# The last superchunk of an attention and ffn layer: read-out turned by TensorE, x added by GpSimd, order and stores changed

**Profile.** One profiled execution on the slowest core, in us unless ns is written; L12 is line 12 of the kernel. 1 busy time (PEld: TensorE's weight loads), 2 busy tenths in 40 slices (PEclk: granted clock), 3 DMA queues, 4 the chain that ended last, 5 costly groups with the idle time before them and its releaser, 6 DMA issues.

```text
span 963.0 us, 19912 instructions; the slowest of 8 cores (956.9 to 963.0 us)
## 1 busy us (share of the span) xinstructions
PE 921.6 (96%) x6916; PEld 612.0 (64%) x6916; DVE 581.7 (60%) x1295; ACT 398.8 (41%) x859; POOL 149.9 (16%) x142
## 2 busy tenths in 40 slices
PE   2899769999999999999999999999999999999997
PEld 1666446667675766767576676756657675666763
DVE  3612577556584765658476465846657575665763
ACT  1345323535254452534436253443624344352642
POOL 2201220120202111020211202021120201112010
PEclk9899889999999999999999999999999999999999
DMA  9999945251535425252441536244143523413334
GB/s 172 155 165 163 167 80 143 60 136 37 143 59 93 102 46 140 47 144 45 110 100 37 138 59 141 47 97 113 35 133 66 142 46 80 129 34 89 67 69 118
DMA packets 130530, 95.01 MB, mean 99 GB/s; under 512 B 105584, under 2 KB 110960, under 8 KB 130432
## 3 DMA queue, kind: packets, MB, share of 16 engines
q1 hardware_dynamic: 115424, 61.76, 25.7%
q0 software_dynamic: 15008, 31.98, 21.1%
HBM read 68.53 MB, written 16.81 MB: 89 GB/s over the span
## 4 chain that ended last, share of the span: by engine, by line
PE 85%; DMA 6%; issue 5%; DVE 2%; POOL 1%; SPq 0%; DVEq 0%; ACT 0%; POOLq 0%; ACTq 0%
PE pD L439 42%; PE pD L427 31%; DMA wvt_sb<-wvt 3%; PE pL L493 3%; DMA t_r<-x 2%; PE pO L608 2%; PE pO L611 1%; PE pA L517 1%; PE pO L567 1%; DMA oT<-o_bf 1%; PE pL L545 1%; PE pA L592 1%; PE pO L560 1%; PE pT L579 1%; DVE o_bf L925 1%
## 5 line engine op out<-in xcount | busy, mean ns | idle before, releaser
L439 PE MATMUL pD<-wo_sb,oT 128*128 128x512 bf16 x512 | 120.2, 389 | 9.7 <-DMA oT<-o_bf 9.5
L427 PE MATMUL pD<-xnT,wq_sb 128*128 128x256 bf16 x1024 | 123.8, 279 | 5.9 <-DMA wq_sb<-wq 4.6
L439 PE MATMUL pD<-wvt_sb,kact 128*128 128x512 bf16 x512 | 119.7, 383 | 3.6 <-DVE wvt_sb L1039 3.6
L427 PE MATMUL pD<-xnT,wk_sb 128*128 128x256 bf16 x1024 | 116.9, 273 | 0.0
L427 PEld LDWEIGHTS pD<-xnT,wq_sb 128*128 128x128 bf16 x1024 | 101.9, 100 | 23.0 <-issue 6.4
L439 PE MATMUL pD<-wv_sb,xnT 128*128 128x512 bf16 x512 | 115.4, 379 | 0.0
L427 PE MATMUL pD<-xk,wkt_sb 128*128 128x256 bf16 x960 | 112.2, 273 | 0.0
L427 PEld LDWEIGHTS pD<-xnT,wk_sb 128*128 128x128 bf16 x1024 | 100.1, 98 | 11.6
L439 PE MATMUL pD<-wrt_sb,xr 128*128 128x512 bf16 x480 | 106.4, 379 | 0.0
L375 POOL TENSOR_TENSOR kact<-krelu 128x512 bf16<-128x512 bf16 x64 | 67.0, 1047 | 210.0 <-ACT krelu L1272 210.0
L427 PEld LDWEIGHTS pD<-xk,wkt_sb 128*128 128x128 bf16 x960 | 91.5, 98 | 12.8 <-issue 3.0
(11 more groups left out here) (140 smaller groups left out, 1189.1 us busy)
## 6 DMA issues: line engine op xcount, KB each, us to landing
F<-x POOLq DMA_DIRECT2D x30, 512.0 KB, 6.1
out<-F SPq DMA_DIRECT2D x30, 512.0 KB, 4.8
xb<-x SPq DMA_DIRECT2D x28, 512.0 KB, 5.5
lbc<-lamrow SPq DMA_DIRECT2D x16, 256.0 KB, 3.8
wq_sb<-wq POOLq DMA_DIRECT2D x2, 1024.0 KB, 22.1
wk_sb<-wk POOLq DMA_DIRECT2D x1, 2048.0 KB, 27.1
wrt_sb<-wrt POOLq DMA_DIRECT2D x1, 2048.0 KB, 25.3
wv_sb<-wv POOLq DMA_DIRECT2D x1, 2048.0 KB, 31.7
```

Of the source, the lines that this page charges most:

```text
L427: m = e.matmul(out=bank[:, t2 * 256:(t2 + 1) * 256], lhsT=wt[:, d * 1024 + (2 * g + t2) * 128:d * 1024 + (2 * g + t2) * 128 + 128], rhs=sr ...
L439: m = e.matmul(out=bank[:], lhsT=src(d), rhs=wt[:, d * 1024 + h2 * 512:d * 1024 + h2 * 512 + 512], start=(d == 0), stop=(d == 7))
```

**Old kernel.**

| what | before |
|---|---|
| median of 3 runs | 966.83 us (964.87 to 967.66) |
| span of the profiled execution, slowest core | 963.0 us |
| spans of the 8 cores | 956.9 to 963.0 us |
| PE busy | 921.6 us, 96% of the span |
| DVE, ACT, POOL busy | 581.7, 398.8, 149.9 us |
| chain that ended last: PE, DMA | 85%, 6% |
| wait of the Wo products for oT, all superchunks | 9.5 us |

**Computes.**

```python
xn = layernorm(x)
# attention: 4 heads of 256, 64 slots each
q, k = silu(xn @ Wq), silu(xn @ Wk);  v = xn @ Wv
f = log_sigmoid(xn @ Wf) / 8;  s = 1 - exp(f)
# per token: decay and update of two states, read with a softmax over the slots
hk = hk * exp(f) + k (x) s;  p = softmax(q * scale . hk)
hv = hv * exp(f) + s (x) v;  o = p . hv
o = o * rsqrt(mean(o * o) + 1e-5) * g_norm_w        # per head
attn = o @ Wo
# ffn
xr, xk = mu * xn + (1 - mu) * xn_of_the_token_before   # mu_r, mu_k
ffn = sigmoid(xr @ W_r) * (square(relu(xk @ W_k)) @ W_v)
out = x + attn + ffn
```

**Patch.** Only the last superchunk is touched. The last tile's read-out is transposed by eight TensorE transposes into the PSUM bank pT and copied to oT by ScalarE, in place of the transposing DMA. The x of the last two tiles is added to F by GpSimd from the SBUF buffers that the layer norm read, in four pieces of 512 columns, in place of two accumulating DMAs. On VectorE the scale and the normalisation of the last tile stand ahead of the second gated ffn product. The last tile is stored by two DMAs of half the columns each.

```diff
@@ -47,12 +47,12 @@
     "v_wo",
 
     "s_seq", "s_rstd", "s_q", "s_k", "s_r", "s_v", "s_kf", "s_ocp", "s_ssq", "s_rms",
-    "s_e", "s_l", "s_lam", "s_gate", "s_sme", "s_xT",
-
-    "g_xn", "g_kact",
+    "s_e", "s_l", "s_lam", "s_gate", "s_sme", "s_xT", "s_oT",
+
+    "g_xn", "g_kact", "g_res",
 
     "t_q", "t_k", "t_r", "t_v", "t_kf", "t_vf", "t_wo", "t_f", "t_d",
-    "t_A", "t_ST", "t_lg", "t_hk", "t_hv", "t_PtT", "t_B", "t_o", "t_xT",
+    "t_A", "t_ST", "t_lg", "t_hk", "t_hv", "t_PtT", "t_B", "t_o", "t_xT", "t_oT",
 )
 
 
@@ -280,6 +280,12 @@
                             in_=row_d[s % 2, :].rearrange("(a p) -> p a", p=128),
                             allow_slow_non_contiguous=True).then_inc(S["d_letc"], 16)
 
+            def store_half(c, h2):
+                w.wait_ge(S["v_wo"], 2 * c + h2 + 1)
+                cols = slice(h2 * 512, (h2 + 1) * 512)
+                e.dma_start(out=out_d[c * 128:(c + 1) * 128, cols], in_=F_of(c)[:, cols]).then_inc(
+                    S["d_out%d" % (c % 2)], 16)
+
             def store(c):
                 w.wait_ge(S["v_wo"], 2 * c + 2)
                 e.dma_start(out=out_d[c * 128:(c + 1) * 128, :], in_=F_of(c)[:]).then_inc(
@@ -338,11 +344,11 @@
                     load_x(6)
                     load_x(7)
             out_by_feature(2 * NS - 2)
-            out_by_feature(2 * NS - 1)
             store(2 * NS - 2)
-            store(2 * NS - 1)
+            store_half(2 * NS - 1, 0)
+            store_half(2 * NS - 1, 1)
             w.wait_ge(S["d_out0"], 16 * NS)
-            w.wait_ge(S["d_out1"], 16 * NS)
+            w.wait_ge(S["d_out1"], 16 * NS + 16)
 
 
         @blk.gpsimd
@@ -374,6 +380,14 @@
                 w.wait_ge(S["t_r"], 8)
                 e.tensor_tensor(out=kact[:, g * 512:(g + 1) * 512], in0=krelu[n % 2][:],
                                 in1=krelu[n % 2][:], op=ALU.mult).then_inc(S["g_kact"], 1)
+
+            def add_x_kept(n):
+
+                c = NCH - 2 + n // 2
+                cols = slice(n % 2 * 512, n % 2 * 512 + 512)
+                w.wait_ge(S["v_vf"], 4 * (NS - 1) + n + 1)
+                e.tensor_tensor(out=F_of(c)[:, cols], in0=F_of(c)[:, cols], in1=x_of(c)[:, cols],
+                                op=ALU.add).then_inc(S["g_res"], 1)
 
             def add_x(c):
                 j = c % 2
@@ -404,8 +418,11 @@
                     square(s, g)
                 if s == 1:
                     normalize(2)
-                add_x(2 * s)
-                add_x(2 * s + 1)
+                if s < NS - 1:
+                    add_x(2 * s)
+                    add_x(2 * s + 1)
+            for n in range(4):
+                add_x_kept(n)
 
 
         @blk.tensor
@@ -479,7 +496,10 @@
 
             def wo(c, h2):
                 w.wait_ge(S["d_wo"], 16)
-                w.wait_ge(S["d_oT%d" % (c % 2)], 16 * (c // 2 + 1))
+                if c == NCH - 1:
+                    w.wait_ge(S["s_oT"], 1)
+                else:
+                    w.wait_ge(S["d_oT%d" % (c % 2)], 16 * (c // 2 + 1))
                 by_token("wo", 2 * c + h2, h2, w_sb["wo"],
                          lambda d: oT[c % 2][:, d * 128:(d + 1) * 128])
 
@@ -612,6 +632,14 @@
                                  rhs=Hv[:, (h // 2) * 256:(h // 2) * 256 + 256], start=False, stop=True)
                     if h % 2 == 1:
                         m.then_inc(S["t_o"], 1)
+
+            def last_out_by_feature():
+                w.wait_ge(S["v_osc"], 4 * NCH)
+                w.wait_ge(S["v_PtT"], 2 * NCH)
+                for i in range(8):
+                    m = e.transpose(out=pT[:, i * 128:(i + 1) * 128], in_=o_bf[1][:, i * 128:(i + 1) * 128],
+                                    identity=identb[:])
+                m.then_inc(S["t_oT"], 1)
 
             def first_tokens(c):
                 w.wait_ge(S["d_id"], 16)
@@ -790,6 +818,7 @@
             r(s, 3)
             for g in range(4):
                 vf(s, g)
+            last_out_by_feature()
             for c in (c0, c1):
                 wo(c, 0)
                 wo(c, 1)
@@ -1027,7 +1056,10 @@
                 j = c % 2
                 f = F_of(c)[:, h2 * 512:(h2 + 1) * 512]
                 w.wait_ge(S["t_wo"], 2 * c + h2 + 1)
-                w.wait_ge(S["d_F%d" % j], 16 * (c // 2 + 1))
+                if c >= NCH - 2:
+                    w.wait_ge(S["g_res"], 2 * (c - NCH + 2) + h2 + 1)
+                else:
+                    w.wait_ge(S["d_F%d" % j], 16 * (c // 2 + 1))
                 e.tensor_tensor(out=f, in0=bank_of("wo", 2 * c + h2)[:], in1=f, op=ALU.add
                                 ).then_inc(S["v_wo"], 1)
 
@@ -1201,9 +1233,9 @@
             normalize_out(c0)
             mean_squares(s, last)
             gated_ffn(s, 0)
-            gated_ffn(s, 1)
             out_scale(s, last)
             normalize_out(c1)
+            gated_ffn(s, 1)
             gated_ffn(s, 2)
             gated_ffn(s, 3)
             for c in (c0, c1):
@@ -1470,6 +1502,10 @@
             squares(c1)
             r(s, 3)
             out_rstd(s, slice(4, 8))
+            w.wait_ge(S["t_oT"], 1)
+            w.wait_ge(S["d_oT1"], 16 * (NS - 1))
+            w.wait_ge(S["t_wo"], 4 * (NS - 1))
+            e.copy(out=oT[1][:], in_=pT[:]).then_inc(S["s_oT"], 1)
 
     return nc
```

**Effect.** Run time stayed within half a per cent, down by 0.18%.

The changed kernel took 964.12 us (median of 12 runs), the kernel before, on the same chip, 966.09 us (12 runs). In one run of the changed kernel and two of the kernel before, part of the cores ran at a lower clock and the time was 1042 to 1105 us; the ratio of the two kernels, here and in all that follows, is taken without such runs. It is 0.9982, 95% interval 0.9974 to 0.9991: 1.7 us less, between 0.9 and 2.5. The forecast was 964.9 us.

The account below looks back on a forecast made before the run. In the last fifteen microseconds TensorE was taken to bound the kernel until its wait for the last tile's transposing DMA ends. Gains of 1.4 us on TensorE and 0.6 us from the store took 966.83 to 964.9 us, range 963.3 to 966.8.

Parts of the forecast that it names:

- TensorE gains 1.4 us: Before the last 16 Wo matmuls: 1.88 us of idle time goes, eight transposes cost some 0.5 us.
- The change takes this DMA out: Last tile's read-out: the transposing DMA that TensorE awaits for 1.88 us is replaced by eight transposes on TensorE.
- The x adds: neither form is on the path, no gain there.: Last x adds, moved from DMA queue to GpSimd: can start near 951, needed after 957, so no gain.
- The normalisation should end near 948.3: Last tile's normalisation, 1.67 us, one ffn product earlier: ends before TensorE arrives at 950.1, so not waited for.
- the fear that its new place holds back the second gated ffn product: Late moved normalisation delays the bank for the first Wo product; TensorE stands some 3.5 us, giving about 968.5 us.
- Half of the store should land 0.6 us earlier.: Kernel's end: with the last tile's 512 KB store halved, half of it lands some 0.6 us earlier.
- the sum of 2.0 us: Total gain forecast: 1.4 us on TensorE plus 0.6 us from the store, 0.2% of 966.83 us.

**Why the prediction was right, and where its steps were not.**

The prediction was 964.9 us, 1.9 us below 966.83 us; measured were 964.12 us and a ratio of 0.9982 to the kernel before on the same chip, 1.7 us less (0.9 to 2.5). All stretches below run from the start of the last 32 ffn matmuls to the end of the span, as means of the eight cores. **The main cause of the gain is that TensorE no longer stands idle before the last tile's product with Wo, and that idle time was made by two kinds of DMA side by side**: the transposing DMA of the last tile's read-out took 4.7 to 5.7 us while two DMAs added x to the output tiles, and 3.04 to 3.09 us in the kernel before with nothing changed but that GpSimd adds x from SBUF. What the two kinds of DMA share was not looked into. Without the wait TensorE ends 14.43 us into the stretch in place of 15.55. The second, smaller cause is the store in halves, worth 0.63 us.

- **"TensorE gains 1.4 us" (1.88 us of idle time less 0.5 us of transposes).** The transposes cost 0.45 us, as taken from two of them in 0.28 us. The gain is 1.58 us between the two slowest cores of the profiles, but 1.12 us in the mean of the eight cores, because the idle time of 1.88 us, read from one core, was the largest: over the cores it runs from 0.91 to 1.88 us, 1.41 in the mean. The sum left out 0.16 us on TensorE's side: the Wo matmuls took 7.23 us in two groups and take 7.07 in one.
- **"The change takes this DMA out", as the reason of that gain.** It is enough, but not needed. The stretch was 19.89 us before. TensorE's transposes alone brought it to 18.65 us, GpSimd's adds alone to 18.65 us, and both, with the normalisation early as well and one store, to 18.67 us. Each removes the same wait, so they do not add up. With both in place, putting the transposing DMA back made the stretch 0.37 us shorter still (17.67 after 18.04): the transposes cost TensorE 0.45 us, and the DMA, at 3.1 us, was waited for by nobody, with the normalisation early.
- **"The x adds: neither form is on the path, no gain there."** This is the step that failed. The accumulating DMAs were on the path already: they stretched the transposing DMA by 1.6 to 2.6 us, and on three of the eight cores the last add itself waited for x, 0.2 to 0.5 us. With everything else of the change in place and x added by DMA again, the adds of both last tiles waited for x, the stretch grew from 18.04 to 19.19 us, and the ratio to the kernel before went to 0.9996. That price comes with the early normalisation, which makes the first of these DMAs start 1.3 us later. With the transposes, the late normalisation and one store, x added by DMA gave 18.65 us, and GpSimd's adds with the early normalisation gave 18.67. So once the transposes are there, these two parts together brought nothing, which agrees with the "no gain" and not with its reason. The trace of the kernel before had shown the stretching: the last tile's transposing DMA took 5.67 us with the x of both tiles moving beside it, and that of the tile ahead, with nothing beside it, 3.1 us.
- **"The normalisation should end near 948.3", and the fear that its new place holds back the second gated ffn product.** That is 5.1 us after the ffn matmuls' start; it was 6.0 us (950.68 - 944.65). VectorE's product of the two scales took 1.05 us and not 0.15, ending when GpSimd's first add of x ended; with x added by DMA again it was 0.16 us, and the normalisation ended at 5.2 us. TensorE reached the transposes at 6.9 us, so nothing was lost. The second gated ffn product started at 5.95 us in place of 3.80, and no bank came late: the Wo matmuls follow the transposes with no gap between them. With GpSimd's adds alone and the normalisation in its old place it ended at 7.4 us (949.96 + 2.69 - 945.29), drawn out by the second of those adds, so beside GpSimd's adds the early place keeps TensorE's transposes from waiting for some 0.5 us; this is an estimate, as that pair was not run.
- **"Half of the store should land 0.6 us earlier."** It was 0.63 us: from the last add to the end 2.39 us with halves, 3.02 us with one store. The kernel before had 3.42 us there; the other 0.40 us was gone in both kernels in which GpSimd adds x and one DMA stores the tile (3.02 and 3.01 us), and the sum did not have it. With TensorE's transposes alone, x still added by DMA, it was 3.14 us, so most of the 0.40 us is not owed to GpSimd's adds. The cause was not tested and stays open.
- **Left out of the sum:** the last add started 0.52 us after TensorE's last matmul in place of 0.17. Eight memsets placed early on VectorE moved this 0.35 us to an earlier add where it is hidden. With and without the memsets it stands, on all eight cores, before VectorE's 2492nd record, counted from the start with the waits, so it belongs to a place in the instruction stream. In the kernel before, that place lies behind the last add; the two waits that GpSimd's adds bring moved it ahead. The Trainium skill, "Runtime: NRT & Kernel Launch", Instruction fetch mechanics, says that instructions are fetched in blocks of 256 and calls the cost of crossing a block mostly hidden; a delay that keeps its number in the stream fits that, and here it is not hidden when it falls on the last add. Whether it is such a block was not shown.

So the sum of 2.0 us met 1.85 us of the stretch by terms that were partly off and balanced: TensorE 1.12 against 1.4, the last add -0.30 against 0, the end behind it 1.03 against 0.6. That they balanced is luck, and the measured time, good to 0.8 us either way, could not have told.

**What to carry to other kernels.**

Before a DMA is taken off the path, look at what else moves while it runs: here the same transposing DMA took 4.7 to 5.7 us beside accumulating DMAs and 3.1 us without them, and taking the neighbours away served as well as replacing it. Parts of a change that remove the same wait are worth that wait once, so time each alone, and then try each out of the whole: here the whole without the transposes was the shortest, 17.67 us against 18.04. For a gain below what times resolve, compare a stretch that starts at a fixed instruction over all cores.

**What the runs showed of the hardware.**

- A GpSimd add holds up VectorE. A VectorE product of 128x4 from two SBUF tiles took 1.05 us beside a GpSimd add of 128x512 f32, and 0.16 us without one; four 128x256 products of two SBUF tiles took 2.69 us in place of 1.67. VectorE's products with one operand in PSUM kept their 0.7 us beside such adds, and the GpSimd adds took 1.26 to 1.28 us throughout. The Trainium skill, "GPSIMD Engine Reference", Specifications, says that GpSimd's SBUF interfaces are shared with VectorE, with contention for VectorE instructions with two SBUF inputs; the trace agrees.
- Eight back-to-back 128x128 bf16 transposes on TensorE took 0.61 us in all and delayed the matmuls behind them by 0.45 us.
- One place in VectorE's stream, before its 2492nd record, cost 0.35 us on every one of the eight cores. With eight instructions added ahead it kept its number and fell on an earlier add.
- A transposing DMA of 256 KB from SBUF to SBUF landed in 3.0 to 3.1 us by itself and in 4.7 to 5.7 us beside two accumulating DMAs of 512 KB each. A store of 512 KB landed in 2.6 us and one of 256 KB in 2.0 us (medians).
